# Another order of the steps in a software pipeline: attention with a quantized feed-forward network, first-norm statistics 15 batches ahead instead of 21

## What was changed

Each engine's step function lists its stages in another order and at other leads. VectorE's first-norm statistics lead the attention normalization by 14 steps (15 to the residual sum) instead of 21, and its weight scales stand at step 6. TensorE's loop starts at another point of its cycle, with the key turn ahead of the turn of the rounded x, and takes the weights up, down, gate, at steps 2, 3 and 4. The weights' total and two of the turns use other banks, and the waits follow.

```diff
--- before.py
+++ after.py
@@ -432,20 +432,20 @@
                 pool.tensor_scalar(hr[:, p, :], h[:, p, :], h_fac[:, p, :], HALF_ROUND, ALU.mult, ALU.add).then_inc(hr_done, 1)
 
             def step(t):
+                t.once(w_scale_down, 6)
+                t.run_pair(rstd1_of, -1)
+                t.run(xc_of, -8)
+                t.run(vare2_of, -8)
+                t.run(rstd2_of, -8)
+                t.run_pair(vare1_of, 0)
                 t.run(q_norm, -2)
-                t.run(v_beside_ones, -4)
-                t.run(x_round, -7)
-                t.run_pair(vare1_of, 0)
-                t.once(w_scale_gate, 4)
-                t.run(h_round, -9)
-                t.run(vare2_of, -6)
-                t.once(w_scale_down, 5)
+                t.run(v_beside_ones, -5)
+                t.once(w_scale_gate, 5)
+                t.run(x_round, -8)
+                t.run(h_round, -10)
                 t.once(w_scale_up, 4)
-                t.run(xc_of, -6)
-                t.run_pair(rstd1_of, 0)
-                t.run(rstd2_of, -6)
-
-            run(step, 9)
+
+            run(step, 10)
 
             def prepare():
 
@@ -569,19 +569,19 @@
             w_sum_gate()
 
             def step(t):
-                t.run(xqT_out, -5)
+                t.once(w_out_gate, 4)
+                t.once(w_columns_out, 4)
+                t.once(w_sum_down, 1)
+                t.run(q_out, 0)
                 t.run(hqT_out, -7)
-                t.once(w_sum_down, 1)
-                t.once(w_sum_up, 1)
-                t.once(w_out_up, 4)
-                t.once(w_out_gate, 3)
-                t.run(q_out, 0)
-                t.once(w_columns_out, 6)
                 t.run(tanh_of, -5)
                 t.run(weigh, -1)
                 t.run(sums_of, -2)
                 t.run(k_out, 0)
-                t.once(w_out_down, 3)
+                t.once(w_sum_up, 0)
+                t.once(w_out_up, 1)
+                t.once(w_out_down, 2)
+                t.run(xqT_out, -4)
 
             run(step, 7)
 
@@ -619,7 +619,7 @@
 
                 pe.wait_ge(filled, 4)
                 pe.wait_ge(w_summed, 3)
-                pe.matmul(outs[:, 0:3], ones[:, :], w_sum[:, :], start=True, stop=True).then_inc(w_total, 1)
+                pe.matmul(gates[:, 0:3], ones[:, :], w_sum[:, :], start=True, stop=True).then_inc(w_total, 1)
 
             def w_turn(j, bank):
 
@@ -629,19 +629,18 @@
                 last.then_inc(w_turned[j], 1)
 
             def w_turn_gate():
+                pe.wait_ge(w_ready[DOWN], 1)
                 w_turn(GATE, gates)
 
             def w_turn_up():
+                w_turn(UP, outs)
+
+            def w_turn_down():
+                w_turn(DOWN, gates)
+
+            def w_column_sums():
+
                 pe.wait_ge(sums_out, 2)
-                w_turn(UP, outs)
-
-            def w_turn_down():
-                pe.wait_ge(w_ready[GATE], 1)
-                w_turn(DOWN, gates)
-
-            def w_column_sums():
-
-                pe.wait_ge(sums_out, 4)
                 pe.wait_ge(w_ready[DOWN], 1)
                 pe.wait_ge(halves_made, 3)
                 for c in range(NC):
@@ -699,16 +698,14 @@
                 pe.wait_ge(v_set, t.count(k))
                 if t.has(k - 5):
                     pe.wait_ge(hqT_done, t.count(k - 5))
-                elif t.has(k - 4):
-                    pe.wait_ge(w_columns_ready, 1)
                 elif t.has(k - 3):
                     pe.wait_ge(sums_out, t.count(k - 1))
                 elif t.has(k - 2):
-                    pe.wait_ge(w_ready[UP], 1)
+                    pe.wait_ge(w_columns_ready, 1)
                 elif t.has(k - 1):
                     pe.wait_ge(sums_out, t.count(k - 1))
                 else:
-                    pe.wait_ge(w_meaned, 1)
+                    pe.wait_ge(w_ready[UP], 1)
                 for r in range(2):
                     for i in range(2):
                         for c in range(GROUPS):
@@ -738,7 +735,7 @@
                 if t.has(k - 1):
                     pe.wait_ge(silu_done, t.count(k - 1))
                 else:
-                    pe.wait_ge(w_ready[DOWN], 1)
+                    pe.wait_ge(w_ready[GATE], 1)
                 pe.transpose(xq_ps, xr[:, p, :], ident_f[:, :]).then_inc(xq_turned, 1)
 
             def project_gate(t, k):
@@ -788,23 +785,23 @@
                 pe.matmul(down_ps, shares_h[:, :], w_columns[:, :], start=False, stop=True).then_inc(downed, 1)
 
             def step(t):
-                t.run(sums_turn, -4)
-                t.run(project_gate, -6)
-                t.run(score, -2)
-                t.run(project_up, -6)
+                t.once(w_turn_gate, 4)
+                t.run(sum_keys, -3)
+                t.run(k_turn, -1)
+                t.run(xq_turn, -5)
                 t.once(w_total_of, 2)
-                t.run(down, -8)
-                t.once(w_turn_down, 4)
-                t.run(sum_keys, -3)
-                t.run(xq_turn, -5)
-                t.run(k_turn, -1)
                 t.run(q_turn, 0)
                 t.once(between_first, 0)
                 t.once(between_first, 1)
-                t.once(w_turn_gate, 2)
-                t.once(w_turn_up, 4)
-                t.once(w_column_sums, 6)
                 t.run(hq_turn, -7)
+                t.once(w_column_sums, 4)
+                t.once(w_turn_down, 3)
+                t.run(sums_turn, -3)
+                t.run(project_gate, -5)
+                t.once(w_turn_up, 2)
+                t.run(score, -1)
+                t.run(project_up, -5)
+                t.run(down, -7)
 
             def unread_products(n):
 
@@ -816,7 +813,7 @@
 
             pe.wait_ge(halves_made, 3)
             unread_products(56)
-            run(step, 8)
+            run(step, 7)
             range_turn()
 
             def batch(t, b):
@@ -867,7 +864,7 @@
             def w_scales():
 
                 dve.wait_ge(w_total, 1)
-                dve.tensor_scalar(w_mean[:, :], outs[:, 0:3], 1.0 / (INNER * D), QUANT_EPS, ALU.mult, ALU.max).then_inc(w_meaned, 1)
+                dve.tensor_scalar(w_mean[:, :], gates[:, 0:3], 1.0 / (INNER * D), QUANT_EPS, ALU.mult, ALU.max).then_inc(w_meaned, 1)
                 dve.wait_ge(w_meaned, 1)
                 dve.reciprocal(w_inv[:, :], w_mean[:, :]).then_inc(w_inverted, 1)
                 dve.tensor_scalar(gate_c[:, :], w_mean[:, 0:1], 0.5 / QMAX, None, ALU.mult).then_inc(w_consts, 1)
@@ -1035,31 +1032,31 @@
                 dve.tensor_scalar(bounded[:, :], range_least[:, :], 0.5, None, ALU.is_ge).then_inc(verdict, 1)
 
             def step(t):
-                t.run(silu_of, -24)
-                t.run(finish, -26)
-                t.run(mean2_of, -22)
-                t.run(h_product, -24)
-                t.once(w_scales, 4)
+                t.run(prod_scale, -17)
+                t.run(x_factor, -16)
+                t.run(x1_of, -15)
+                t.run(h_factor, -18)
+                t.run_pair(neg_mean1, -1)
+                t.run(silu_of, -17)
+                t.run(stats2_of, -15)
+                t.run(finish, -19)
+                t.run(mean2_of, -15)
+                t.run(h_product, -17)
                 t.run(stats1_of, 0)
+                t.run(x_peak_of, -15)
+                t.run(h_peak_of, -17)
+                t.once(w_scales, 6)
+                t.run(x_amp_of, -15)
+                t.run(out_scale, -18)
+                t.run(denom_of, -14)
+                t.run(h_amp_of, -17)
+                t.run(x_inv_of, -15)
+                t.run(gate_scale, -15)
                 t.run(mean1_of, 0)
-                t.run(x_peak_of, -22)
-                t.run(h_peak_of, -24)
-                t.run(prod_scale, -23)
-                t.run(x_amp_of, -22)
-                t.run(denom_of, -21)
-                t.run(h_amp_of, -24)
-                t.run_pair(neg_mean1, 0)
-                t.run(x_inv_of, -22)
-                t.run(attn_of, -21)
-                t.run(gate_scale, -22)
-                t.run(out_scale, -25)
-                t.run(x1_of, -21)
-                t.run(x_factor, -22)
-                t.run(h_factor, -24)
-                t.run(stats2_of, -21)
-                t.once(range_of, 55)
-
-            run(step, 26)
+                t.run(attn_of, -14)
+                t.once(range_of, 48)
+
+            run(step, 19)
             verdict_of()
 
             def prepare():
```

More of the change, by code:

```diff
@@ L631, in w_turn_gate @@
             def w_turn_gate():
+                pe.wait_ge(w_ready[DOWN], 1)
                 w_turn(GATE, gates)
             def w_turn_up():
-                pe.wait_ge(sums_out, 2)
                 w_turn(UP, outs)
             def w_turn_down():
-                pe.wait_ge(w_ready[GATE], 1)
                 w_turn(DOWN, gates)
             def w_column_sums():
-                pe.wait_ge(sums_out, 4)
+                pe.wait_ge(sums_out, 2)
                 pe.wait_ge(w_ready[DOWN], 1)
```

## The computation

```python
def attention(memory, query, b, seq_len):
    k_mem, v_mem = jnp.split(memory, 2, axis=2)
    Q = split_heads(query, 16) * 8 ** (-0.5)
    logits = einsum('bhqd,bhkd->bhqk', Q, split_heads(k_mem, 16)) + b
    logits = logits + MASK_VALUE * (1.0 - valid)      # valid: key number < seq_len
    return softmax(logits) @ split_heads(v_mem, 16)   # heads joined again

def weight_quant(w):
    scale = 1.0 / clip(mean(abs(w)), 1e-05)
    return clip(round(w * scale), -1.0, 1.0) / scale

def act_quant(x):
    scale = 127.0 / clip(max(abs(x), axis=-1), 1e-05)
    return clip(round(x * scale), -128.0, 127.0) / scale

def bitlinear(x, w):
    return einsum('bsi,oi->bso', act_quant(x), weight_quant(w))

x = x + attention(ctx, layernorm(x), b, seq_len)      # x (32,128,128), ctx (32,128,256)
n = layernorm(x)
x = x + bitlinear(silu(bitlinear(n, w_gate)) * bitlinear(n, w_up), w_down)   # inner size 512
```

## The kernel as it stood

| what | value |
|---|---|
| time, median of 3 runs | 180.42 us (180.18 to 181.02) |
| the profiled execution | 179.99 us, span 178.2 us |
| PE busy | 150.4 us (84%) |
| DVE busy | 151.7 us (85%) |
| ACT busy | 135.5 us (76%) |
| POOL busy | 107.1 us (60%) |
| chain that ended last | PE 66%, DVE 13%, issue 11%, POOL 4% |

### One profiled run, no edit

One profiled execution on the slowest core, in us unless ns is written; L12 is line 12 of the kernel. 1 busy time (PEld: TensorE's weight loads), 2 busy tenths in 40 slices (PEclk: granted clock), 3 DMA queues, 4 the chain that ended last, 5 costly groups with the idle time before them and its releaser, 6 DMA issues.

```text
span 178.2 us, 6184 instructions
## 1 busy us (share of the span) xinstructions
PE 150.4 (84%) x1949; PEld 94.4 (53%) x1979; DVE 151.7 (85%) x677; ACT 135.5 (76%) x235; POOL 107.1 (60%) x273
## 2 busy tenths in 40 slices
PE   2998709999999999999999999999999999865341
PEld 2974305555555655555555565555555555443130
DVE  2607786499999999998999999999999998999981
ACT  2168814889999999998999999999999999854310
POOL 6439006548676768685868676767676765555310
PEclk9999995899999999999999999999999999999955
DMA  3999970000000000000000000000000000001001
GB/s 63 331 319 327 327 231 4 2 7 0 15 18 15 20 15 18 15 20 18 18 15 18 15 20 15 20 15 20 17 18 15 18 15 18 17 18 31 17 15 35
DMA packets 12945, 9.60 MB, mean 54 GB/s; under 512 B 1008, under 2 KB 12272, under 8 KB 12912
## 3 DMA queue, kind: packets, MB, share of 16 engines
q1 hardware_dynamic: 11424, 8.39, 16.1%
q10 hardware_dynamic: 1488, 0.80, 1.6%
HBM read 7.09 MB, written 2.10 MB: 52 GB/s over the span
## 4 chain that ended last, share of the span: by engine, by line
PE 66%; DVE 13%; issue 11%; POOL 4%; DMA 2%; ACT 1%; DVEq 0%; POOLq 0%; ACTq 0%
PE scores L691 20%; PE outs L716 14%; PE ups L668 8%; PE outs L775 6%; PE ups L762 4%; PE turned L731 4%; PE gates L742 3%; PE turned L787 3%; DVE stats L882 3%; DMA seq_i<-in_seq_len 2%; PE turned L680 2%; DVE mean L888 1%; DVE h L983 1%; DVE h_peak L989 1%; ACT sums_sb L542 1%
## 5 line engine op out<-in xcount | busy, mean ns | idle before, releaser
L533 ACT ACTIVATE probs<-scores,bias_all 128x2048 f32<-128x2048 f32 x32 | 63.0, 1970 | 8.3 <-PE scores L691 2.7
L691 PE MATMUL scores<-qT,kT 32*128 32x512 f32 x256 | 37.4, 655 | 4.2
L423 POOL TENSOR_SCALAR xr<-xc,x_fac 128x128 f32<-128x128 f32 x32 | 11.8, 370 | 39.9 <-DVE h_fac L1001 19.6
L716 PE MATMUL outs<-probs,v_ones 128*32 128x128 f32 x1024 | 35.4, 280 | 0.0
L716 PEld LDWEIGHTS outs<-probs,v_ones 128*32 128x32 f32 x1024 | 26.6, 111 | 5.8 <-issue 2.9
L432 POOL TENSOR_SCALAR hr<-h,h_fac 128x512 f32<-128x512 f32 x32 | 22.2, 693 | 3.7 <-issue 2.0
L983 DVE SCALAR_TENSOR_TENSOR h<-ups,prod_s,silu_g 128x512 f32<-128x512 f32 x32 | 23.2, 724 | 0.5 <-issue 0.5
L559 ACT ACTIVATE tanh_g<-gates,gate_s 128x512 f32<-128x512 f32 x32 | 22.1, 691 | 0.3
L973 DVE SCALAR_TENSOR_TENSOR silu_g<-tanh_g,gates 128x512 f32<-128x512 f32 x32 | 21.8, 682 | 0.0
L989 DVE TENSOR_REDUCE h_peak<-h 128x1 f32<-128x512 f32 x32 | 21.7, 677 | 0.1
L668 PE MATMUL ups<-ident_f,q_apart 128*128 128x128 f32 x128 | 20.4, 283 | 0.5 <-DVE h L983 0.2
(11 more groups left out here) (92 smaller groups left out, 307.5 us busy)
## 6 DMA issues: line engine op xcount, KB each, us to landing
ctx_all<-in_ctx SPq DMA_DIRECT2D x1, 2048.0 KB, 15.1
result<-x_all SPq DMA_DIRECT2D x32, 64.0 KB, 1.5
ctx_all<-in_ctx SPq DMA_DIRECT2D x1, 1024.0 KB, 11.4
ctx_all<-in_ctx SPq DMA_DIRECT2D x2, 256.0 KB, 5.5
ctx_all<-in_ctx SPq DMA_DIRECT2D x1, 512.0 KB, 8.4
x_all<-in_x SPq DMA_DIRECT2D x1, 512.0 KB, 9.2
x_all<-in_x SPq DMA_DIRECT2D x2, 128.0 KB, 4.8
w_raw<-in_w_gate ACTq DMA_DIRECT2D x1, 256.0 KB, 5.3
```

The source lines that it names most:

```text
L533: act.activation(probs[:, p, :, :].rearrange("p h q -> p (h q)"), scores[:, :], ACT.Exp, bias=bias_all[:, t.at(k)], scale=SCALE).then_inc( ...
L691: last = pe.matmul(scores[:, 512 * g:512 * (g + 1)], kT[rows, p, :], qT[rows, p, :], start=True, stop=True)
L716: last = pe.matmul(sums_ps[32 * c:32 * (c + 1), 128 * r:128 * (r + 1)], pair[:, 32 * i:32 * (i + 1)], probs[:, p, 2 * (4 * r + c) + i, :], ...
```

## Timing with the edit

The edit saved 2.8% of the run time.

| | before | after |
|---|---|---|
| time, median of 4 runs | 180.6 us (180.18 to 181.02) | 175.36 us (175.07 to 175.87) |
| ratio, 95% interval | | 0.9715 (0.9686 to 0.9745) |
| profiled execution, its span | 179.99 us, 178.2 us | 175.24 us, 173.5 us |
| PE, DVE busy | 150.4 us, 151.7 us | 148.0 us, 145.2 us |
| mean granted clock of TensorE | 0.956 | 0.965 |

What follows compares the result with a forecast made beforehand. TensorE was taken to set the pace at 4.40 us a batch, with VectorE's statistics holding it at the start. Gains of 4.2 + 0.8 + 0.9 = 5.9 us, less 0.4 for new waits, gave 174.9 us, range 173.2 to 178.0.

Steps and rivals of the forecast that it cites:

- The queue: VectorE at the start: eight statistics pairs instead of 18, 0.66 us each, stay ahead of batch 0's residual sum, there near 20.5 us.
- The wait's term: TensorE at the turn of key 3: its 4.50 us stand for batch 0's residual sum goes, a gain of 4.2 us.
- The clock: TensorE after the old wait: most of the low-clock loss comes back, about 0.8 us plus 0.9 in the following step.
- The first term: TensorE where a weight turn (0.4 us beyond full speed) and the scores stand: about 0.8 us back from the clock.
- The steady loop: Middle of the run: TensorE keeps 4.40 us a batch, 4.24 busy; six more batches with statistics should cost little.
- The rival of 0.25 us a step: VectorE late by 0.25 us in each of 27 steady steps, 6.8 us against 5.9: 181.3 us; slower had chance 0.05.
- New waits on weight copies: Waits on weight copies under the new orders: 0.4 us of the gain given back.
- The drain: End of the kernel, after the last scores product: should keep its length, no gain or loss.

## Review

### Why the prediction was right, and where its terms were off

**The cause.** The measured gain of 5.2 us (180.6 to 175.36) comes from the shorter queue of statistics on VectorE. The kernel before took the first-norm statistics of 22 batches before it came to the attention of batch 0. The turn of key 3 on TensorE writes the PSUM bank in which that attention is still unread, so it stood for 4.5 us, from 21.96 to 26.46 us. With nothing changed but VectorE's lead (14 batches between statistics and attention instead of 21), the kernel took 174.37 us against 180.57. With all the other new orders and the old lead it took 181.02. The new places of the weights' turns and copies are thus not the cause.

**The queue, right.** The prediction took 18 pairs (the statistics of one batch and their mean and variance) at 0.66 us behind the weights' totals, of which eight should remain, and a residual sum near 20.5 us. It began at 20.53. A pair took somewhat more (with the lead alone, 11 pairs in 7.57 us, 0.69 each), which cost nothing, as TensorE came to the turn of key 3 only at 22.46. The wait's term was a little small: 4.2 us were forecast, as one weight turn more was to make TensorE ask later, and it came to 4.4 (5.59 us gained from the scores of batch 2 to those of batch 3, less 1.15 for the clock). TensorE came to the turn of key 3 at 2.67 us behind the scores of batch 2, in the kernel before at 2.73: the additional weight turn cost nothing.

**The clock, right in kind, 0.4 us too small.** While TensorE stood, its granted clock began to fall (0.94 over the 4.4 us of the wait), and it was 0.52 for the next 6.6 us, the lower of the two levels (1.2 GHz) for nearly all of that stretch. The window over the wait, before the change:

```profile
22.00:26.40 4.40, 0.00 (x0) 0.00 (x0) 3.45 (x18) 0.73 (x2) 0.00 (x0) 0.94 0.81 257
```

The prediction gave this 0.8 us up to the scores product of batch 3 and 0.9 in the step behind it, 1.7 us. With 56 products that nobody reads in the old wait, and the wait as long as before, these two parts shrank by 1.15 and 0.96 us, 2.1 in all, and the time by 2.0. The first term was undersized: it named 0.4 us for the weight turn and left about as much for the rest. From start to start, the four pieces between the wait and that product took 0.24, 0.85, 0.86 and 0.56 us at the low clock (key turn, query turn, weight turn, turned sums) and 0.14, 0.45, 0.43 and 0.32 at the full one: 1.17 us more, of which the weight turn has 0.43. So of the 6.2 us that the lead alone brings, about 2.0 are the clock's and 4.2 the wait's own. The clock's price is not a fixed share of the wait: with the new orders and the old lead a wait of 4.07 us cost about 1.1 us by it, at a granted clock of 0.74 over the same 6.6 us.

**The steady loop, right.** It was to keep 4.40 us a batch although the statistics of six or seven more batches now run beside it. The scores products of before and after are 4.40 us apart in nearly every step, with one of 4.6 us in each kernel, and TensorE is busy 4.24 to 4.25 us of a 4.40 us window with statistics and without. The rival of 0.25 us a step did not come.

**New waits on weight copies, wrong.** The prediction gave back 0.4 us for them. The steps in which they lie took 4.15 to 4.37 us, no longer than the steady ones: nothing was given back there.

**The drain, wrong.** It was to keep its length, a term put at nothing, and it grew from 21.11 to 22.32 us between the last scores product and the last residual. The prediction read the new order of VectorE as the old cycle with shifted batch numbers. That holds for the stages that run for every batch, but not for the one action that runs once: the range test stands at the end of a numbered step, and the rotation moved the last batch's rounding factor from the end of that step to the head of the next, behind the test's five instructions (1.9 us). The factor is what the last rounding on GpSimd, the turn, the down product and the residual wait for. With the range test moved behind the factor and nothing else changed, the kernel took 174.04 us instead of 175.36, and the drain 21.17 us.

**Why the sum still held.** Up to the last scores product the change gave 6.54 us where 5.5 were forecast net (5.9 less 0.4): the wait 4.4 for 4.2, the clock 2.1 for 1.7, and nothing given back where 0.4 was. The drain took 1.2 where none was forecast. 6.54 - 1.21 = 5.33 us; measured 5.2; predicted 5.5, from 180.42. The total, 174.9 against 175.36, was as near as it was by luck: an undersized gain met an overlooked loss. The wait and the clock by themselves carry the forecast that the kernel becomes faster.

**Open.** Whether the rest of the new orders brings anything is not settled. The new kernel with its range test put right (174.04, 173.63 to 174.19) and the old one with the lead alone (174.37, 173.95 to 174.68) overlap, and from first to last scores product they differ by 0.20 us.

### What to carry to other kernels

A stage that runs ahead on an in-order engine is a queue that the first dependent result has to stand behind: size its lead by when the other engine asks for that result. Moving some of the queue into a wait that exists anyway brought nothing that could be measured here once the lead was short (174.37 us with the lead alone, 174.04 with all new orders and the range test put right, and the two sets of runs overlap). When a wait of several microseconds on TensorE is removed, add what the products behind it lose to the lower clock, taken from the trace over every product of that stretch and not only the longest ones: here it was 2.1 us behind a wait of 4.5 us, and about 1.1 behind one of 4.07. When a loop is rotated, list the actions that run once and check what of the first and last batch changed sides with them.

### What the runs showed that was not expected

- The long lead also ties VectorE to the input. With the old lead in the new order, where three pairs fall into the wait for the weights' total, VectorE reached batch 16 before the last piece of x had landed (at 22.40 us) and stood 1.43 us for it. So the pairs moved into the earlier wait brought little at a lead of 21, while with the short lead batch 16 comes only after the residual sum of batch 0.
- Filling a wait with products that nobody reads is worth 2.0 us of 180.57 here by itself, with 3.3 us of such products in a gap of 4.6 us; the remaining 1.27 us of it stayed idle, and the granted clock was 1.00 in the windows over the gap and behind it.
